# Attention in a fused transformer block: order of the x copy, of the query and key bias and of the value products

### What does this kernel compute?

```
def _L0_attn_ref(x, qkv_w, qkv_b, out_w, out_b):     # 16 heads of width 16
    qkv = (x @ qkv_w + qkv_b).reshape(b, s, 3, h, hd)
    q, k, v = (qkv[:, :, 0], qkv[:, :, 1], qkv[:, :, 2])
    logits = jnp.einsum('bqhd,bkhd->bhqk', q, k)
    causal_mask = jnp.triu(jnp.ones((s, s), bool), 1)
    logits = jnp.where(causal_mask, -jnp.inf, logits) * scale
    att = jax.nn.softmax(logits, axis=-1)
    out = jnp.einsum('bhqk,bkhd->bqhd', att, v).reshape(b, s, d)
    return out @ out_w + out_b

h = h + _L0_attn_ref(_layernorm(h, axis=-1), ...)
```

### Which lines change?

In ScalarE's list the copy of the turned x goes between the exponentials of quad 0 and those of quad 1; it stood behind both. In VectorE's list the query and key bias goes ahead of the copy of quad 0's turned exponentials; it stood between the copies of quads 0 and 1. In TensorE's list the value products go ahead of the turn of quad 3; they stood behind it. No operation is added or removed.

```diff
@@ act_attention
             def step(b, back=True, more=True):
-                for r in range(2):
-                    exps(b, r)
+                exps(b, 0)
                 if more:
                     turn_x(b + 1)
+                exps(b, 1)
                 if back:
                     outputs(b - 1)
                 for r in range(2, QUADS):
@@ dve_attention
                 maxima(b)
                 if answer:
                     add_resid(b - 2)
-                turn_probs(b, 0)
                 if not last:
                     queries_keys(b + 1)
-                turn_probs(b, 1)
+                for r in range(2):
+                    turn_probs(b, r)
                 if not first:
                     weigh(b - 1)
                 if not last:
@@ pe_attention
                 if back:
                     turn_heads(b - 1, first_back)
                 turn_probs(b, 2)
-                turn_probs(b, 3)
                 if more:
                     values(b + 1)
+                turn_probs(b, 3)
                 if back:
                     turn_back(b - 1)
```

### Where does the old version spend its time?

How to read it: one execution, slowest core, us unless ns; L and a number is a source line. 1 busy time by engine, 2 the same in 40 slices (tenths; PEclk the granted TensorE clock), 3 DMA queues, 4 the chain that set the end, 5 groups by cost and what they waited for, 6 DMA issues and landing times. The chain is left out here.

```text
span 753.5 us, 12680 instructions
## 1 busy us (share of the span) xinstructions
PE 669.6 (89%) x4153; PEld 485.2 (64%) x4153; DVE 509.1 (68%) x1319; ACT 369.7 (49%) x839; POOL 295.1 (39%) x249
## 2 busy tenths in 40 slices
PE   7789999998999998999996689899899896888786
PEld 5477777776566688999994556466467562543344
DVE  1658888887562224444225779999999999865985
ACT  0456666665411122222212666876876863715773
POOL 0011111110015203311211068888888886830535
PEclk9989999999999999999998799999999997888996
DMA  9900000000406137667624202202202202000003
GB/s 250 347 7 1 0 0 0 0 1 1 127 17 234 43 80 287 199 241 269 227 93 113 99 14 86 99 14 87 99 13 86 100 13 86 1 0 1 0 13 86
DMA packets 21008, 64.80 MB, mean 86 GB/s; under 512 B 4288, under 2 KB 12644, under 8 KB 16996
## 3 DMA queue, kind: packets, MB, share of 16 engines
q1 hardware_dynamic: 18851, 58.48, 22.9%
q0 software_dynamic: 2112, 5.77, 2.4%
HBM read 57.53 MB, written 6.70 MB: 85 GB/s over the span
## 5 line engine op out<-in xcount | busy, mean ns | idle before, releaser
L1368 DVE TENSOR_TENSOR_SCAN arena<-ps,arena 128x452 f32<-128x452 f32 x128 | 133.6, 1086 | 7.0 <-ACT ps L833 2.1
L531 POOL TENSOR_TENSOR arena<-arena 128x904 f32<-128x904 f32 x64 | 124.5, 1946 | 33.8 <-DVE arena L1368 29.5
L833 ACT ACTIVATE ps<-arena,sh_w 128x448 f32<-128x448 f32 x128 | 78.9, 631 | 56.4 <-DVE arena L1368 56.1
L1694 PE MATMUL ps<-work,arena 128*128 128x128 f32 x704 | 82.7, 275 | 2.6 <-DMA arena<-in_ex_w 2.6
L1694 PEld LDWEIGHTS ps<-work,arena 128*128 128x128 f32 x704 | 80.9, 192 | 3.4 <-ACT work L680 2.9
L606 ACT ACTIVATE work<-ps,work 113x113 f32<-113x113 f32 x256 | 67.4, 413 | 31.5 <-DVE work L975 31.5
L1358 DVE TENSOR_TENSOR arena<-arena,ps 128x904 f32<-128x904 f32 x64 | 69.0, 1078 | 11.0 <-PE ps L1867 10.9
L470 POOL TENSOR_TENSOR xT<-work 128x452 f32<-128x452 f32 x16 | 15.1, 942 | 141.0 <-DVE work L961 141.0
L577 POOL DMA_INDIRECT answers_e<-work,slot_token x22 | 21.5, 979 | 115.1 <-DVE work L1145 114.5
L975 DVE CUSTOM_DVE_ANT_0 ps<-ps,const 113x113 f32<-113x113 f32 x256 | 60.5, 314 | 7.0 <-PE ps L1493 7.0
L1885 PE MATMUL ps<-arena,const 128*128 128x452 f32 x96 | 44.5, 588 | 10.6 <-POOL arena L531 10.6
(11 more groups left out here) (269 smaller groups left out, 1335.5 us busy)
## 6 DMA issues: line engine op xcount, KB each, us to landing
arena<-in_ex_w SPq DMA_DIRECT2D x22, 1024.0 KB, 5.3
arena<-c_rows SPq DMA_DIRECT2D x8, 1808.0 KB, 6.5
arena<-in_ex_w SPq DMA_DIRECT2D x8, 512.0 KB, 9.2
rows_in<-xn SPq DMA_DIRECT2D x4, 448.0 KB
xn<-answers_e SPq DMA_DIRECT2D x4, 448.0 KB
out<-resid SPq DMA_DIRECT2D x8, 224.0 KB
arena<-in_patches SPq DMA_DIRECT2D x3, 576.0 KB, 6.1
sh_w<-in_sh_w SPq DMA_DIRECT2D x1, 1536.0 KB, 12.0
```

What stands on the lines that cost most here:

```text
L531: pool.tensor_tensor(read[kp], state[kp], c_all[par][:, 2 * c:2 * c + 2, :].unsqueeze(2).broadcast_to([P, 2, KT, N]), ALU.mult)\
L833: act.activation(decay_ps(n)[:, :, 1:], delta[par].rearrange("p k (b s) -> p (k b) s", b=GB)[:, :, 1:], ACT.Exp, scale=a_neg[:, 2 * c + n: ...
L1368: dve.tensor_tensor_scan(state[kp][:, n].rearrange("p k s -> p (k s)"), decay_ps(n).rearrange("p q s -> p (q s)"), drive[kp][:, n].rearran ...
L1694: last = pe.matmul(ps[:, bank, m * ETILE:(m + 1) * ETILE], held, xgT[par][:, k, :], start=k == 0, stop=k == KT - 1, skip_group_check=True)
```

### How fast was the old version?

| what | value |
|---|---|
| time, median of 3 runs | 754.79 us (753.95 to 756.84) |
| profiled execution, own time | 755.41 us |
| profiled execution, span | 753.5 us |
| busy in the span: TensorE / VectorE / ScalarE / GpSimd | 89% / 68% / 49% / 39% |
| mean granted TensorE clock | 0.952 |
| one step of the attention (starts of the scores at 128.02 and 137.18 us) | 9.16 us |
| steps of the attention | 16 |

### What did the forecast say?

The prediction took VectorE's division as the likely new limit once TensorE's gap closed. Over 15 steps it put the gain between 4.5 and 8.7 us, took 5.2, and forecast 749.6 us, range 746.0 to 752.8.

### Did it help?

The edit saved 0.86% of the run time.

| what | before | after |
|---|---|---|
| time, median | 752.55 us (8 runs, 748.32 to 756.84) | 747.52 us (8 runs, 745.18 to 750.20) |
| ratio | | 0.9914, 95% interval 0.9885 to 0.9942 |
| profiled execution, own time / span | 755.41 / 753.5 us | 745.19 / 743.2 us |
| mean granted TensorE clock of that execution | 0.952 | 0.971 |
| fourth to last copy of turned x (12 steps) | 58.77 to 168.69: 9.160 us a step | 56.43 to 163.81: 8.948 us a step |

The kernel is faster by 0.86% by the ratio, about 6.5 us (4.4 to 8.7 by the interval). The two medians alone differ by 5.0 us, a quotient of 0.9933, which lies inside that interval. A steady step of the attention fell by 0.21 us.

What follows compares the result with a forecast made beforehand.

Steps and rivals of the forecast that it cites:

- TensorE's gap ahead of the queries and keys closes: In each attention step, TensorE's 0.58 us wait for ScalarE's copy of turned x goes; products start about 131.95, not 132.52.
- VectorE's division becomes the new limit, so that a step gains 0.3 us of 0.58: Ahead of the turn back: bias first, division ends about 136.3, turn back waits until 136.4, reachable at about 136.1.
- the sum: Over 15 attention steps: gain between 4.5 us (0.3 a step) and 8.7 us (0.58 a step); 5.2 us taken.
- the value products ahead of quad 3's turn cover ScalarE's late exponentials: On TensorE ahead of quad 3's turn: value products cover ScalarE's exponentials, which end about 0.3 us later.
- The rival that the prediction named, later copies that hold back the scores: Later copies and exponentials delay scores and turns another 0.3 us; step stays 9.16 us, about 755 us; no separate chance.

### Why was the prediction right in its direction, in part by luck in its size, and wrong in its limit?

The main cause of the measured gain is that ScalarE now copies the turned x between the exponentials of quad 0 and those of quad 1 (a quad is a bank of four heads). Before, ScalarE made eight exponentials ahead of that copy though x lay ready 0.70 us earlier, and TensorE stood idle 0.58 us in each step, waiting for it. With this copy alone moved, the kernel ran in 0.9921 of the time before (0.9893 to 0.9949), and the steady step fell from 9.160 to 8.807 us. The other two moves without it made the kernel slower, 1.0045 (1.0011 to 1.0079), with a step of 9.403 us.

- Step "TensorE's gap ahead of the queries and keys closes": right. After the change no idle time of its matmuls stands there. The stretch from the turn of x to the products takes 0.86 us instead of 1.58, so it gave 0.72 us and not the 0.58 of the gap.
- Step "VectorE's division becomes the new limit, so that a step gains 0.3 us of 0.58": wrong, both in the limit and somewhat in the size. The step gained 0.21 us. The division did end about where it was forecast, 4.40 us behind the start of the queries and keys (by the forecast about 4.35), and the turn back did follow it; but this held the turn back 0.09 us longer and not the nearly 0.3 of the sum, and taking it away gained 0.01 us. With the bias put back in its old place the division ended 0.42 us ahead of the turn back, and the step was still 8.939 us, beside 8.948 with all three moves. (The prediction counts three operations of VectorE from the bias to the division; there are four, which changes nothing in its sum.)
- Step "the value products ahead of quad 3's turn cover ScalarE's late exponentials": true, but it left out what comes behind that turn, and the sum put that at nothing. The turned exponentials of quad 3, the last of the four banks, must be copied out of their bank, 0.55 us on ScalarE, before the next scores can write it. Before, the value products ran during that copy; now they run ahead of it, and the scores wait. They took 1.39 us instead of 1.04 in a step that shows it, and from the turn back to the output product it was 1.66 us instead of 1.25. Two kernels differ in this move alone, both with the copy of x moved and the bias in its old place. Without the move, the stretch from the queries and keys to the turn back takes 4.73 us and that from the turn back to the output product 1.26; with it, 4.37 and 1.75. So it saved 0.36 us, in which TensorE otherwise waits for the exponentials, and lost 0.49 us, and the step is 8.807 us without it and 8.939 with it.
- The rival that the prediction named, later copies that hold back the scores, was thus in part at work: a later copy did hold back the scores. But it returned only part of the gain, and it came from the moved value products and not from the later start of the exponentials.
- The sum: predicted 749.6 us, or 5.2 us less than 754.79; measured 0.9914 of the time before, about 6.5 us less (4.4 to 8.7), or 5.0 by the medians. The order of the work explains 3.9 us of it in the two traces: 12 steady steps at 0.21 us (2.54), the first step from 8.23 to 7.29 us (0.94), and the next two at 0.21 us each, an estimate from the steady ones (0.42). The prediction had priced the first step like any other; it took 7.29 us in all four kernels in which the copy of x is moved, and 8.23 in the two in which it is not. So the total was near the forecast in part by luck: the 3.9 us that the order explains are below 4.5 us, the lower end of the forecast sum.
- The rest is not shown to come from the order. In the traces the attention is 5.7 us shorter (first copy of x to the first normalised row behind the attention: 156.9 and 151.2 us); 1.9 us of that lie in the second and third steps, where the granted clock differed. There the clock fell twice to the lower level in the kernel before and once in the kernel after. The granted clock is the third number from the end of each of these rows by stretch, of the kernel before and then of the kernel after:

```profile
40.00:42.00 2.00, 2.00 (x11) 2.00 (x11) 0.52 (x1) 0.19 (x1) 0.00 (x0) 0.50 0.00 0
50.00:52.00 2.00, 2.00 (x12) 2.00 (x11) 0.43 (x1) 0.79 (x4) 0.00 (x0) 0.50 0.00 0
```

```profile
38.00:40.00 2.00, 2.00 (x10) 2.00 (x11) 1.57 (x14) 2.00 (x10) 0.00 (x0) 0.50 0.03 10
50.00:52.00 2.00, 2.00 (x18) 1.85 (x17) 1.97 (x5) 1.62 (x6) 1.06 (x2) 1.00 0.00 0
```

Half is 1.2 GHz and one is 2.4 GHz. These are single executions. From the end of the attention on, where the code is the same, the two profiled executions differ by another 5.5 us (567.0 and 561.5) at mean clocks of 0.94 and 0.96, and four kernels with one or two of the three moves took 560.9 to 563.3 us there. So the 10.3 us between the two spans must not be credited to the change.

After the change the turned-back heads for the output product lay ready at 133.83 us, but that product started at 134.59, behind the scores that waited for quad 3. The Trainium skill, "TensorE: Matmul & The Clock Gate", section "The mechanism", says that matmuls start and end in program order, with no reordering; this trace agrees. Before the change the turned x was there at 131.35 us, and its copy, behind eight exponentials, ran at 132.05. The Trainium skill, "TensorE: Matmul & The Clock Gate", section "Architectural detail: the array is 16× 32×32, not 1× 128×128", says that ScalarE and VectorE run strictly first in, first out; this trace agrees there as well.

### What carries over to other kernels?

Where one engine feeds a nearly full one from an ordered list, put the operation that the full engine waits for ahead of work whose users come later; here that one move was worth 0.35 us in a step of 9.16. When an operation is moved, look at what its old place covered: the value products had hidden a copy of 0.55 us, and moving them ahead of its source cost 0.49 us and saved 0.36. Try the parts of such a reordering alone as well; the step was shortest here with one of the three, 8.807 us beside 8.948, a difference that the times of the whole kernels (0.9921 and 0.9914 of the time before) do not show.

### What was not expected of the hardware?

The opening steps of the attention differ by more than the order of the work accounts for: the second and third took 20.95 us in the profiled execution before and 18.66 after, at mean granted clocks of 0.84 and 0.91. In both, TensorE had idled more than usual in the stretch ahead of the first fall (0.65 us busy of 2 us from 36 to 38 before, 0.11 us after), and in the kernel before again ahead of the second (0.88 us busy of 2 us from 46 to 48). That the idle time caused the falls is not shown: in the kernel before, 0.39 us busy of 2 us from 28 to 30 was followed by a full clock until 38. Nor does the number of falls alone set the length: in the four kernels with one or two of the three moves the clock fell once, and the two steps took 19.22 to 20.91 us.
